# Relative-position products over the visible columns of each table, both halves in one matmul, and another order of the first attention scores

**Trace summary.** How to read it: one execution, slowest core, us unless ns; L and a number is a source line. 1 busy time by engine, 2 the same in 40 slices (tenths; PEclk the granted TensorE clock), 3 DMA queues, 4 the chain that set the end, 5 groups by cost and what they waited for, 6 DMA issues and landing times. The chain is left out here.

```text
span 2806.7 us, 71516 instructions
## 1 busy us (share of the span) xinstructions
PE 2728.8 (97%) x27108; PEld 2639.6 (94%) x27108; DVE 1925.3 (69%) x4824; ACT 1571.1 (56%) x3084; POOL 1257.4 (45%) x1539
## 2 busy tenths in 40 slices
PE   6999997999999999999999998998999999999999
PEld 6999996999999999999999997898999999999999
DVE  7732223999999999999999997774444344434443
ACT  4433323999999999999999997342111111111110
POOL 3200003888888888888888884650000001000000
PEclk9999997999999999999999999999999999999999
DMA  4558776132232232232232222785111125110101
GB/s 154 194 178 247 223 220 215 44 73 53 58 73 56 56 73 56 56 72 57 56 73 56 60 56 74 243 270 180 34 51 51 34 67 219 50 34 34 50 17 51
DMA packets 274834, 274.99 MB, mean 98 GB/s; under 512 B 98240, under 2 KB 247232, under 8 KB 274432
## 3 DMA queue, kind: packets, MB, share of 16 engines
q1 hardware_dynamic: 265232, 229.99, 28.1%
q0 software_dynamic: 9328, 41.29, 4.8%
HBM read 172.36 MB, written 98.87 MB: 97 GB/s over the span
## 5 line engine op out<-in xcount | busy, mean ns | idle before, releaser
L815 PE MATMUL out_ps<-pT_hi,values 64*128 64x384 f32 x2592 | 739.1, 356 | 1.3 <-issue 0.8
L791 POOL TENSOR_TENSOR pr_o<-rel 128x384 f32<-128x384 f32 x864 | 701.4, 846 | 36.4 <-POOLq L200 30.2
L815 PE MATMUL out_ps<-pT_lo,values 64*128 64x384 f32 x2592 | 685.3, 335 | 0.0
L956 ACT ACTIVATE probs<-probs,lowest 128x768 f32<-128x768 f32 x648 | 610.1, 941 | 25.4 <-DVE lowest L909 15.5
L905 DVE TENSOR_TENSOR pT_lo<-turn_ps,pT_hi 128x768 fp32r<-128x768 f32 x648 | 617.5, 953 | 2.4 <-ACT pT_hi L935 2.2
L935 ACT ACTIVATE pT_hi<-turn_ps 128x768 fp32r<-128x768 f32 x648 | 526.9, 813 | 8.1 <-PE turn_ps L836 4.8
L894 DVE CUSTOM_DVE_ANT_0 probs<-score_ps,pr_o 128x384 f32<-128x384 f32 x864 | 453.9, 551 | 19.7 <-PE score_ps L806 8.6
L806 PE MATMUL score_ps<-keys,queries 64*128 64x384 f32 x1944 | 443.5, 358 | 12.6 <-PEq L200 7.7
L806 PE MATMUL score_ps<-keys 64*128 64x384 f32 x1944 | 442.2, 354 | 1.9 <-DVE low L894 1.0
L815 PEld LDWEIGHTS out_ps<-pT_lo,values 64*128 64x128 f32 x2592 | 421.9, 185 | 0.0
L815 PEld LDWEIGHTS out_ps<-pT_hi,values 64*128 64x128 f32 x2592 | 418.0, 185 | 1.9 <-issue 1.9
(11 more groups left out here) (144 smaller groups left out, 5516.6 us busy)
## 6 DMA issues: line engine op xcount, KB each, us to landing
qk_parts<-qkv_parts SPq DMA_DIRECT2D x72, 384.0 KB, 2.8
ml_raw<-in_w_up SPq DMA_DIRECT2D x16, 1152.0 KB, 6.1
ml_raw<-in_w_down SPq DMA_DIRECT2D x16, 1152.0 KB, 5.4
rel_q<-qk_parts POOLq DMA_DIRECT2D x48, 288.0 KB, 4.7
v_parts<-qkv_parts SPq DMA_DIRECT2D x36, 384.0 KB, 3.2
queries<-qk_parts SPq DMA_DIRECT2D x72, 192.0 KB, 3.5
keys<-qk_parts SPq DMA_DIRECT2D x48, 288.0 KB, 5.5
keys<-qk_parts SPq DMA_DIRECT2D x72, 192.0 KB, 3.4
```

What stands on the lines that cost most here:

```text
L791: last = pool.tensor_tensor(bias[c][:, half * CH:(half + 1) * CH].rearrange("p (a h w) -> p a h w", h=BH, w=BW), rows, cols, ALU.add)
L815: last = pe.matmul(out_ps[:, r, 0:CH].rearrange("p (a c) -> p a c", a=2), values[rows, kt, :], part[rows, :, j // 2 * WIDE:(j // 2 + 1) * ...
L956: act.activation(at, at, ACT.Exp, scale=-1.0, bias=lowest[tile][:, 0:1], accum_out=sums[p2][:, qt, c:c + 1]).then_inc(exped, 1)
```

**Timings so far.**

| | us |
|---|---|
| median of 3 runs (lowest, highest) | 2800.16 (2799.3, 2800.5) |
| profiled execution, time | 2808.58 |
| profiled execution, span | 2806.7 |

**Computes.**

```python
attn = einsum('bqc,bkc->bqk', q * scale, k)
coords = arange(H)[:, None] - arange(H)[None, :] + (H - 1)      # 0 .. 94
Rh, Rw = rel_pos_h[coords], rel_pos_w[coords]                   # tables of 95 rows x 64
rel_h = einsum('bhwc,hkc->bhwk', r_q, Rh)
rel_w = einsum('bhwc,wkc->bhwk', r_q, Rw)
attn = softmax(attn + rel_h[..., :, None] + rel_w[..., None, :])
x = shortcut + attn @ v @ proj + b                              # then LayerNorm, MLP, shortcut
```

**Change tried.** The tables are laid out with zeroes around them, high and low parts in one tensor, such that a query tile's 64 columns of each (48 + 16 offsets) are reached with one address pattern. Each query tile has one matmul of 256 columns (high and low parts of 64 + 64 columns side by side) in place of two of 190 that accumulated. VectorE sums the two halves while it empties the bank; before, ScalarE emptied it. A stored row has 128 columns where it had 190. In the attention steps without a value product, the three score matmuls of key tile 0 come first, then those of tile 1; before, they alternated.

```diff
-GW = 2 * REL
+SPAN = 16
+SEEN = GRID + SPAN
+GW = 2 * SEEN
+PAD = 8
...
-        rel_hi, rel_lo = n.sb("rel_hi", [P, 2 * REL], F32R), n.sb("rel_lo", [P, 2 * REL], F32R)
+        rel_parts = n.sb("rel_parts", [P, 2, 4 * SEEN + SPAN], F32R)
...
+        def seen(tile):
+            first, apart = PAD + 2 * SPAN - BH * (tile // 3), REL + 1 - BW * (tile % 3) + BH * (tile // 3)
+            return rel_parts[:, :, first:first + 2 * apart].rearrange("p q (s c) -> p q s c", s=2)[:, :, :, 0:SEEN]
...
 # TensorE, rel_products
-                            for q, tab in enumerate((rel_hi, rel_lo)):
-                                last = pe.matmul(gp[(p + e) % 2][:, a, 0:2 * REL], qst[p][:, t * P:(t + 1) * P],
-                                                 tab[:, :], start=(q == 0), stop=(q == 1))
+                            last = pe.matmul(gp[(p + e) % 2][:, a, :].rearrange("p (q s c) -> p q s c", q=2, s=2),
+                                             qst[p][:, t * P:(t + 1) * P], seen(HALF * p + t), start=True, stop=True)
...
 # ScalarE, read_rel (taken out: it was called behind read_out, and ahead of v's copy)
-                        act.activation(gs[s][:, 2 * e - 4 * s:2 * e - 4 * s + tiles, :], gp[(p + e) % 2][:, 0:tiles, :],
-                                       ACT.Copy).then_inc(g_ev, 1)
...
 # VectorE, called behind split, and behind v's low part
+                def add_rel(r, p, j):
+                    def piece(e, tiles):
+                        v.wait_ge(g_mm, GPIECES * r + e + 1)
+                        s = min(e // 2, 1)
+                        if e in (0, 2):
+                            v.wait_ge(g_out[s], 16 * r + 16)
+                        v.tensor_reduce(gs[s][:, 2 * e - 4 * s:2 * e - 4 * s + tiles, :],
+                                        gp[(p + e) % 2][:, 0:tiles, :].rearrange("p a (q c) -> p a c q", q=2),
+                                        axis=AX.X, op=ALU.add).then_inc(g_ev, 1)
...
 # load_terms
-        rows = bass.AP(scr["g"].tensor, base + GRID - 1 - BH * gi, [[BW * GW - 1, BH], [GW, BW], [1, GRID]])
-        cols = bass.AP(scr["g"].tensor, base + REL + GRID - 1 - BW * a, [[BW * GW, BH], [GW - 1, BW], [1, GRID]])
+        rows = bass.AP(scr["g"].tensor, base + SPAN - 1, [[BW * GW - 1, BH], [GW, BW], [1, GRID]])
+        cols = bass.AP(scr["g"].tensor, base + SEEN + SPAN - 1, [[BW * GW, BH], [GW - 1, BW], [1, GRID]])
...
 # TensorE, attention step without a value product, or with the first of a group
-                        if more:
+                        if more and product:
                             for i in range(3):
                                 for r in range(2):
+                                    score(g, p, s, r, i)
+                        elif more:
+                            for r in range(2):
+                                for i in range(3):
                                     score(g, p, s, r, i)
```

More of the change, by code:

```diff
@@ L121, in phase_qkv @@
             rstd = [e.sb(f"n1_rstd{i}", [P, 1]) for i in range(3)]
-            table, warm = e.sb("n1_table", [P, 2 * REL]), e.sb("n1_warm", [P, 1])
+            table, warm = e.sb("n1_table", [P, PAD + 2 * REL + 2]), e.sb("n1_warm", [P, 1])
         qst = [n.sb(f"rel_q{i}", [P, HALF * P], F32R) for i in range(2)]
@@ L126, in phase_qkv @@
         tp = [n.ps(f"n1_tp{i}", [P, 512]) for i in range(3)]
-        gp = [n.ps(f"rel_ps{i}", [P, 512])[:, 0:2 * GW].rearrange("p (a c) -> p a c", a=2) for i in range(2)]
+        gp = [n.ps(f"rel_ps{i}", [P, 512])[:, 0:4 * GW].rearrange("p (a c) -> p a c", a=2) for i in range(2)]
         x_in = [n.sem(f"n1_x_in{i}") for i in range(3)]
@@ L252, in _ @@
                     for j, src in enumerate(("rel_h", "rel_w")):
-                        sp.dma_start(table[half * HD:(half + 1) * HD, j * REL:(j + 1) * REL],
+                        sp.dma_start(table[half * HD:(half + 1) * HD, PAD + j * (REL + 1):PAD + j * (REL + 1) + REL],
                                      io[src]).then_inc(table_in, 16)
@@ L391, in _ @@
                 early_steps(pe, early)
-                pe.wait_ge(tab_step, 3)
+                pe.wait_ge(tab_step, 6)
                 for u in range(2, 4):
@@ L432, in read_out @@
                                    bias=bias).then_inc(yq_done, 1)
[L434 to L439, removed]
-                        act.activation(gs[s][:, 2 * e - 4 * s:2 * e - 4 * s + tiles, :], gp[(p + e) % 2][:, 0:tiles, :],
-                                       ACT.Copy).then_inc(g_ev, 1)
-                    rel_pieces(piece, j)
                 def early(r, j):
@@ L488, in _ @@
                 early_steps(act, early)
-                act.sem_inc(g_ev, 2)
                 for u in range(2, 4):
@@ L497, in body @@
                             read_out(u, ch, oc, number(u, ch, oc))
-                            read_rel(rel_round(u, ch), p, oc)
                     qk_rounds(act, u, body)
@@ L507, in _ @@
                     for t in range(TT):
-                        read_rel(rel_round(4 + half, t // 3), (t // 3) % 2, t % 3)
                         act.wait_ge(v_y, TT * half + t + 1 + RING)
@@ L561, in early @@
                             low_piece(u, piece)
+                def add_rel(r, p, j):
[7 more added lines that the diff above has]
+                                        axis=AX.X, op=ALU.add).then_inc(g_ev, 1)
+                    rel_pieces(piece, j)
                 def constants():
@@ L568, in constants @@
                     v.tensor_scalar(con["q_bias"][:, :], con["qk_b"][:, 0:KC], -SCALE, None, ALU.mult).then_inc(bias_done, 1)
+                    used = slice(0, PAD + 2 * REL + 2)
+                    for at in (slice(0, PAD), slice(PAD + REL, PAD + REL + 1), slice(PAD + 2 * REL + 1, PAD + 2 * REL + 2)):
+                        v.memset(table[:, at], 0.0).then_inc(tab_step, 1)
                     v.wait_ge(table_in, 64)
+                    v.wait_ge(tab_step, 3)
                     v.tensor_scalar(table[:, :], table[:, :], 1.0 / SCALE, None, ALU.mult).then_inc(tab_step, 1)
[L572 to L575, removed]
+                    v.wait_ge(tab_step, 4)
+                    v.tensor_copy(rel_parts[:, 0, used], table[:, :]).then_inc(tab_step, 1)
+                    v.wait_ge(tab_step, 5)
+                    v.tensor_tensor(rel_parts[:, 1, used], table[:, :], rel_parts[:, 0, used].bitcast(F32),
                                     ALU.subtract).then_inc(tab_step, 1)
@@ L579, in _ @@
                 v.sem_inc(v_y, RING)
+                v.sem_inc(g_ev, 2)
                 for u in range(2, 4):
@@ L584, in body @@
                             split(oc, number(u, ch, oc), NCH * u + ch)
+                            add_rel(rel_round(u, ch), p, oc)
                     qk_rounds(v, u, body)
@@ L599, in _ @@
                                         vparts[t % 3][:, :, 0, :].bitcast(F32), ALU.subtract).then_inc(v_lo, 1)
+                        add_rel(rel_round(4 + half, t // 3), (t // 3) % 2, t % 3)
 def load_queries(sp, scr, front, gi, h):
```

**Estimate beforehand.** The prediction took TensorE to bound the table-product stage, busy 146 of 150 us. From 2800 us it took 22.9 for matmuls, added 1 for the later last store and took 4 for score order: 2774 us, range 2765 to 2786.

**Outcome.** New time over old: 0.9878, so faster.

The changed kernel takes 2768.22 us (4 runs, 2767.88 to 2768.56) against 2800.33 (4 runs, 2799.3 to 2801.69) of the kernel before: ratio 0.9878, 95% interval 0.9865 to 0.9891, 32.1 us less. The forecast was 2774 us, within 2765 to 2786.

A forecast was written before the change was run, and what follows sets the result against it.

The forecast's parts named there:

- two accumulating matmuls to one of 256 columns: Table products on TensorE: one matmul at 0.118 us in place of 0.224 per query tile, 22.9 us less over 216 tiles.
- let the shorter round eat this: Table-product stores: waits fall somewhat with 128 columns for 190, VectorE inherits them, and no gain is counted.
- a later last store: End of the table products, with emptying moved from ScalarE to VectorE: the last store comes later, 1 us taken off the gain.
- order of the first scores: First attention steps: tile 0's three matmuls first start VectorE 0.45 us sooner for some 11 steps; 5 us, 1 given back.
- The other side: Table-product stage: VectorE waiting for stores delays splits and products, 1.3 us in each of 24 rounds, 2805 us; slower: chance 0.03.

**Why the forecast was near, and where its steps missed.**

The forecast was 2774 us, 26 less than 2800; measured were 2768.2, 32.1 less. The main cause of the gain is the one it named: each table product takes one matmul of 256 columns in place of two that accumulate. With two matmuls put back the kernel took 2787.39 us, 19.2 more. The second cause is the smaller stores, which the forecast saw and left out of its sum: alone, they gained the kernel before 12.5 us.

The terms, each as a difference of medians in us:

| step | forecast | measured |
|---|---|---|
| two accumulating matmuls to one of 256 columns | -22.9 | -19.2 (two of 128 columns 2787.39, one of 256 2768.22) |
| stored rows of 128 columns in place of 190 | 0, "let the shorter round eat this" | -11.0 to -12.5 (small stores alone 2789.34; kernel before 2800.33, or 2801.89 beside it) |
| matmuls and copies of 128 columns in place of 190, still two, still ScalarE | part of the first | about 0 (2787.75 from 2789.34, less the 1.6 for the order of the scores) |
| emptied by VectorE, once the stores are small | +1 for a later last store | not resolved, -0.4 (2787.39 from 2787.75, runs up to 2 us around both) |
| order of the first scores | -4 | -1.6 (2768.22, with the old order 2769.82) |

Each row starts where another ends, so that they lead from 2800.33 to 2768.22 by construction, and their sum proves nothing. Most of them compare kernels of different sets of runs, in which the kernel before differed by up to 2 us.

That the forecast came within 6 us was in part luck. It left out 11 to 12.5 us of gain at the stores, and took 3.7 us too much for the matmuls and 2.4 too much for the order of the scores, which offset about half of that. With the stores counted at their size and the rest as it was, it would have said 2762 to 2763 us, below its own range.

**Matmuls.** The step was: a table matmul costs 0.112 us with 190 columns though product matmuls cost 0.176 with 384, so something besides columns sets the pace, and one of 256 should cost 0.118. It held. A group of four tiles, with one product matmul, takes 1.07 us with eight matmuls of 190 columns, 1.07 with eight of 128, and 0.65 with four of 256 (0.12 each), so the number of matmuls counted and the columns left out did not: putting back two matmuls, with the columns still cut to 128, brought back 19.2 us of a computed 22.7. By the Trainium skill, "TensorE: Matmul & The Clock Gate", section "LDWEIGHTS (loading the stationary operand)", the load of weights takes the weight columns over 1.2, thus 107 ns for 128 columns (an estimate from the page); the 112 ns measured at both 128 and 190 columns agree with a floor of that kind. The profile's own rows of weight loads last 0.19 us each, but overlap and start 0.11 us apart. No run here changed the weights, so that the load is the floor isn't shown. Of the missing 3.5 us, the traces show some 3 us at one stop between k and v: VectorE's sum stood behind ScalarE's wait for a store of k, TensorE idled 2.44 us and then lost 1.7 us at the lower clock. With two matmuls it idled 1.1 us there and the clock stayed up.

**Stores and waits.** The forecast saw that ScalarE, which empties the banks, waited 91.5 us for the stores of the table products and TensorE 9.1 us for ScalarE, and that these stores shrink by a third; it then took the gain for spent, as rounds grow shorter. This step failed. With the stores alone made small, and ScalarE, copies and matmuls as before, the kernel gained 12.5 us (ratio 0.9952, 0.9936 to 0.9969): the stores land after 5.3 and 2.9 us in place of 7.0 and 4.3, TensorE waits 0.5 us in place of 9.1, and the attention's first matmul follows the last table product sooner (6.4 us in place of 8.0). The 9.1 us were also read too cheaply, as idle time alone. The first stop, of 2.14 us and behind a store of k (the other five were behind stores of table products), was followed by 6.8 us at half the clock and so cost some 5.5 us; over all six stops of that execution, 6.7 us by the clock come on top of the 9.1. I had then taken it that every stop is followed by a slow stretch, and that is wrong too: only three of the six were, and in a second profile of the kernel before the same first stop idled 2.30 us and the clock stayed at 1.00.

My first explanation after the result was wrong as well: I took the move of the emptying to VectorE for what ended the stops. The move alone, with the old stores, does gain 5.3 us (2794.58 against 2799.83, ratio 0.9977, 0.9968 to 0.9987); but with small stores it made 0.4 us, less than the spread of the runs. Each is a cure for the same lateness, and they don't add. The smaller stores are the larger cure; that the stops go because the stores land sooner is read from the traces, as no run changed the landing without the bytes.

**First attention steps.** In these steps TensorE scores two key tiles with three matmuls each, and the change puts tile 0's three first in place of alternating. I expected VectorE to start 0.45 us sooner in some 11 steps, 4 us in all. It starts 0.17 us sooner (1.47 us behind TensorE in place of 1.64), and the step falls from 2.26 to 2.09 us; with the old order put back alone the kernel took 2769.82 us, 1.6 more. The saving was mis-sized because the alternating order delays only tile 0's third matmul: it starts 0.96 us after the step's begin there and 0.81 with the new order, while the second starts 0.48 us after the begin under both. The matmuls of the two tiles overlap, so those of tile 1 that stand between cost tile 0 little.

**The other side.** The forecast's way to a slower kernel, that VectorE in its waits for stores would hold up its other work and so the products, did not come: it waited 1.1 us for these stores.

**What to carry to other kernels.**

When short matmuls cost more than their columns' share, join them before narrowing them: 190 to 128 columns gave nothing, two to one gave 19 us. When TensorE shows stops, look at the granted clock and the matmul spacing behind each: a stop of 2.1 us cost 5.5 here and one of 2.3 us no more than its idle time. If the engine that empties its banks waits for a store, try the bytes of the store. Two cures for one wait are to be counted once.

**What the runs showed of the hardware.**

- A float32r matmul with 128 weight columns has the same spacing, 0.112 us, with 128 and with 190 moving columns; with 256 it is 0.120, with 384 0.174 to 0.176.
- Between 2.1 and 2.9 us, the length of an idle time didn't say whether the clock falls. TensorE ran at half clock behind idle times of 2.14 us (granted clock 0.51 over the next 6.8 us) and of 2.21, 2.29, 2.30, 2.41, 2.44 and 2.46 us (0.71 to 0.75 over the next 6 to 7 us). It kept 1.00 behind 1.1 and 1.28 us, behind 2.30 us at the first stop of the kernel before in its second profile, and behind 2.94 us in the kernel before emptied by VectorE.
- Two chains of score matmuls on 64 rows each overlap: at half clock a tile's matmuls of 384 columns stand 0.32 us apart, and six of both tiles start within 1.28 us.
- Stores cut from 475 to 320 KB land after 5.3 in place of 7.0 us, and those cut from 380 to 256 KB after 2.9 in place of 4.3 (medians).
